# Second attention of a two-layer kernel: another order of scores, value products and turns on TensorE, with the second half of the scores read in two parts

## The chip, the cores and the metric

The kernel is written for one Trainium2 chip and runs on its 8 cores at once. Each core takes two of the 16 sequences and needs nothing from the others. The metric is device time in microseconds (us) of the slowest core. Engines are named as the profile names them: PE (TensorE, matrix products), DVE (VectorE), ACT (ScalarE), POOL (GpSimd) and SP (SyncE, which issues transfers).

## The reference

Two layers, each an attention over a context of 1601 rows followed by a mixture of experts, with layer norms ahead. The change lies in the second attention:

```python
kv = context @ Wkv                      # context: 16 x 1601 x 128
k, v = jnp.split(kv, 2, axis=-1)
q = x @ Wq                              # x: 16 x 256 x 128, 16 heads of 64
dots = jnp.einsum('bhnd,bhmd->bhnm', q, k) * SCALE
dots = dots - (1.0 - mask.astype(jnp.float32))[:, None, :, None] * MASK_NEG
attn = jax.nn.softmax(dots, axis=-1)
out = jnp.einsum('bhnm,bhmd->bhnd', attn, v)
return out.reshape(b, n, h * d) @ Wout + bout
```

The mask is per query row here, so it is added to a whole row of scores.

## The kernel before

The second attention (`cross_attention_1`) works on 32 units per core: unit d is one pair of heads (8 pairs), one tile of 128 queries (2 tiles) and one sequence (2 sequences). A unit's two heads are i = 0 and 1. Per unit these things happen, each on one engine:

- **scores(d, half)**, PE: the keys are cut into chunks c = 0 to 3 of 512, 512, 512 and 65 columns. Half 0 makes chunks 0 and 1, half 1 makes chunks 2 and 3, for both heads, each in three f16 passes. The tensor `score` has two PSUM banks per head, so both halves of every unit use the same banks.
- **take**, DVE: adds the mask, writes the scores to an SBUF row `e` of 1601 columns and keeps the least value of what it read (the scores are negated). It counts `s_sub`, for which PE waits before it writes the banks again. **least_of** joins the leasts of the halves.
- **exp**, ACT, over the whole row, with the sum; **reciprocal**, DVE; **normalise**, POOL.
- **t** (turns), PE: 13 transposes per head in four jobs; the results are copied to `eT` by ACT (five of a unit's eight jobs) or DVE (three).
- **pv** (value products), PE: `eT` times V; ACT copies the result out.

Beside them run jobs that make what later units need: **k** (K of one pair, four chunks, scaled by ACT and split by POOL into two f16 parts), **q** (split by ACT and DVE) and **v** (13 row tiles per sequence and half, copied by DVE). All jobs but scores share four PSUM banks in turn: a job waits until the job four places ahead of it has been copied out.

Every engine runs through the same list of steps, so the list sets the order on each of them. PE, DVE and ACT take the parts of a step that are theirs, in the list's order; ACT runs exp(s) at the end of step s; POOL normalises unit s-1 at the start of step s and then splits the step's K. DVE runs the two reciprocals of unit s-1 in step s behind the first entry's takes. The list of step s before:

```python
return [*half[0], *most, *pv, *v, *k, *other, *half[1], *first, *second]   # pv of s-2, turns of s-1
```

K of pair n is made in steps 2n-3 and 2n-2 (that of pair 1 whole in step 0), q in step 2n-3. Steps 29 to 31 have no k, q or v. `project` multiplies by Wout at the end, into the score banks.

Of the kernel before, what the change touches and what calls it, by code (L numbers as in the profile page):

```python
# [26 lines left out]
P = 128  # L27
# [9 lines left out]
K_RING = 4  # L37
# [1356 lines left out]
def cross_attention_1(nc, sh, a, B, SQ):  # L1394
# [24 lines left out]
    SLOTS, BANKS, QPAIRS = 4, 4, 4  # L1419
    TB = BANK // P  # L1420
    assert 2 * DH == P and B == 2 and QT == 2 and INNER == 2 * BANK and NC == 4 and HP == 8 and K_RING == 4
# [11 lines left out]
    for n in range(1, PAIRS1):  # L1433
        b, p = divmod(n, HP)
        extra[max(0, QT * n - 3)].append(("q", b, p))

        for c in range(NC):
            extra[0 if n == 1 else QT * n - 3 + c // 2].append(("k", b, p, c))
    extra[U + 1].append(("y", 0))

    def step(s):

        first, second = ([("t", s - 1, i, c) for c in range(NC)] if 1 <= s <= UNITS else [] for i in range(2))
        pv = [("pv", s - 2)] if s >= 2 else []
# [19 lines left out]
    with ExitStack() as ctx:  # L1464
        def sb(name, shape, dt=F32):
            return ctx.enter_context(nc.sbuf_tensor("a1_" + name, shape, dt))
# [11 lines left out]
        least2 = [sb(f"least2_{i}", [P, 2]) for i in range(SLOTS)]  # L1478
# [44 lines left out]
        def taken(i, half):  # L1523

            return score[:, 2 * BANK * i:2 * BANK * i + (SK - 2 * BANK if half else 2 * BANK)]
# [29 lines left out]
        def _(pe):  # L1555
# [249 lines left out]
        def _(dve):  # L1805
# [37 lines left out]
            def take(d, i, half):  # L1843

                b, _, q = unit(d)
                u = 2 * d + i
                if i == 0:
                    dve.wait_ge(s_score, 2 * d + half + 1)
                if half == 0 and d >= 2:

                    dve.wait_ge(s_filled, jobs.filled(("t", d - 2, i, NC - 1)))
                w = slice(0, 2 * BANK) if half == 0 else slice(2 * BANK, SK)
                nc.vector.tensor_scalar(e[u % SLOTS][:, w], taken(i, half), sh.mask_fill[:, b * QT + q:b * QT + q + 1], None,  # L1853
                                        ALU.add, ALU.min, accum_out=least2[u % SLOTS][:, half:half + 1]).then_inc(s_sub, 1)
# [401 lines left out]
```

## Time and profile before

| | |
|---|---|
| median of 3 runs | 636.38 us (636.06 to 637.16) |
| the profiled execution | 637.67 us; span of its slowest core (core 1) 635.9 us |
| spans of the cores | 631.5 to 635.9 us |
| PE busy, share of the span | 597.5 us, 94% |
| DVE, ACT, POOL busy | 448.4 us (71%), 458.6 us (72%), 298.7 us (47%) |
| second attention on core 1 | about 257 to 598 us |

The span is the time from the first to the last instruction of a core. Shares are averages over four stages with different limits; only the stretch from about 257 to 598 us belongs to the second attention. A matmul's row is as long as its pipeline, so it overlaps the next row by 0.06 to 0.1 us: the time that a piece of work takes on PE is read from its start to the start of what follows.

### The profile page before, as it was taken

What the parts mean: (1) busy time and instruction counts of PE and PEld (TensorE: products, weight loads), DVE (VectorE), ACT (ScalarE), POOL (GpSimd) and SP (SyncE); (2) the same over time, 40 slices, a digit from 0 to 9 for tenths busy, and PEclk for the clock granted to TensorE, in tenths of its full rate; (3) what the DMA queues carried; (4) which work ended last, traced back from release to release, by engine and by line L of the source; (5) the groups of instructions that cost most, each with busy time, mean ns of one, the idle gap of its engine ahead of it and who ended that gap; (6) DMA issues with size and microseconds to landing.
All of it is one profiled execution on the core that took longest, in us unless ns stands there. A gap on an engine that the chain in (4) does not pass through costs nothing. (4 is left out here: it accounts for less than half of the span.)

```text
span 635.9 us, 15470 instructions; the slowest of 8 cores (631.5 to 635.9 us)
## 1 busy us (share of the span) xinstructions
PE 597.5 (94%) x5602; PEld 362.7 (57%) x5602; DVE 448.4 (71%) x1084; ACT 458.6 (72%) x1308; POOL 298.7 (47%) x445
## 2 busy tenths in 40 slices
PE   7779999999999989699999999999999999999877
PEld 5433322442233355267777777777777777768635
DVE  3769999788888856576667676765767666665356
ACT  3769999899999975467767676665576767667434
POOL 1332215145345500375655747476676767643224
PEclk9999999999999999899999999999999999999879
DMA  7037721000000000000000001000000000000000
GB/s 186 15 78 148 233 54 26 15 15 1 2 2 2 2 2 26 13 1 3 2 2 2 2 2 34 3 1 2 2 2 6 18 23 2 2 1 3 2 0 18
DMA packets 19571, 15.08 MB, mean 24 GB/s; under 512 B 8052, under 2 KB 17015, under 8 KB 19368
## 3 DMA queue, kind: packets, MB, share of 16 engines
q1 hardware_dynamic: 19496, 14.09, 8.9%
q8 instruction: 45, 0.74, 0.5%
q14 instruction: 30, 0.25, 0.1%
HBM read 10.67 MB, written 0.26 MB: 17 GB/s over the span
## 5 line engine op out<-in xcount | busy, mean ns | idle before, releaser
L951 ACT ACTIVATE a_e<-a_score,a_neg_max 128x256 f32<-128x256 f32 (+1 forms) x416 | 189.4, 610 | 12.5 <-DVE a_neg_max L1059 12.3
L1853 DVE TENSOR_SCALAR_CACHE_REDUCE a_e<-a_score,mask_fill 128x577 f32<-128x577 f32 (+1 forms) x128 | 131.7, 1047 | 46.9 <-PE a_score L1630 46.9
L1797 POOL TENSOR_SCALAR a_e<-a_e,a_recip 128x1601 f32<-128x1601 f32 x64 | 102.0, 1604 | 119.2 <-DVE a_recip L1865 119.2
L1059 DVE TENSOR_REDUCE a_neg_max<-a_score 128x2 f32<-128x512 f32 (+1 forms) x208 | 132.2, 676 | 28.7 <-PE a_score L781 28.3
L951 ACT ACTIVATION_READ_ACCUMULATOR a_e<-a_score,a_neg_max 128x1 f32 (+1 forms) x416 | 130.1, 343 | 0.0
L1696 ACT ACTIVATE a_eT<-a_bank 128x512 f32<-128x512 f32 (+1 forms) x160 | 77.5, 533 | 44.3 <-PE a_bank L1594 44.2
L1703 ACT ACTIVATE a_e<-a_e,a_least 128x1601 f32<-128x1601 f32 x64 | 103.5, 1621 | 1.5 <-DVE a_least L1860 1.5
L1594 PE MATMUL a_bank<-ident,a_e 128*128 128x128 f32 (+1 forms) x832 | 99.3, 276 | 2.8 <-POOL a_e L1797 2.8
L1607 PE MATMUL a_bank<-a_eT,v 128*64 128x128 f32 (+1 forms) x1664 | 98.0, 274 | 0.7 <-DVE a_eT L1829 0.7
L1607 PEld LDWEIGHTS a_bank<-a_eT,v 128*64 128x64 f32 (+1 forms) x1664 | 90.2, 137 | 13.8 <-issue 12.7
L1594 PEld LDWEIGHTS a_bank<-ident,a_e 128*128 128x128 f32 (+1 forms) x832 | 89.6, 140 | 7.0 <-issue 4.1
L558 POOL TENSOR_TENSOR a_vn<-a_v,a_recip 128x32 f32<-128x32 f32 (+1 forms) x104 | 24.8, 238 | 128.7 <-DVE a_recip L1069 121.0
L1630 PE MATMUL a_score<-k,a_qT 64*128 64x512 f16 (+1 forms) x768 | 77.5, 335 | 5.5 <-DVE a_e L1853 5.0
L779 PE MATMUL a_score<-a_q_op,a_k_op 128*128 128x512 f16 (+1 forms) x208 | 80.2, 386 | 1.9 <-issue 1.4
L781 PE MATMUL a_score<-a_fillT,ident_bf 128*128 128x512 bf16 (+1 forms) x208 | 78.9, 379 | 0.0
L794 PE MATMUL a_attn_acc<-a_e,a_vn 128*32 128x256 f32 (+1 forms) x832 | 66.1, 391 | 2.8 <-POOL a_vn L558 1.8
L1756 POOL TENSOR_TENSOR k<-a_k_in,k 128x512 f16<-128x512 f32 (+1 forms) x60 | 56.9, 949 | 5.0
L1687 ACT ACTIVATE a_k_in<-a_bank 128x512 f32<-128x512 f32 (+1 forms) x60 | 28.8, 504 | 39.6 <-PE a_bank L1580 36.2
L779 PEld LDWEIGHTS a_score<-a_q_op,a_k_op 128*128 128x128 f16 (+1 forms) x208 | 20.2, 97 | 63.7 <-ACT a_e L951 34.7
L1829 DVE COPY a_eT<-a_bank 128x512 f32<-128x512 f32 (+1 forms) x96 | 49.7, 550 | 8.1 <-PE a_bank L1594 7.2
L1630 PEld LDWEIGHTS a_score<-k,a_qT 64*128 64x128 f16 x768 | 30.3, 95 | 42.8 <-issue 8.8
L794 PEld LDWEIGHTS a_attn_acc<-a_e,a_vn 128*32 128x32 f32 (+1 forms) x832 | 16.6, 108 | 40.6 <-issue 28.5
(258 smaller groups left out, 688.1 us busy)
## 6 DMA issues: line engine op xcount, KB each, us to landing
a_k_op<-a_k_parts SPq DMA_DIRECT2D x28, 100.1 KB, 2.2
a_mask_i<-in_mask_BxSxS_ik SPq DMA_DIRECT2D x3, 512.0 KB, 8.9
a_mask_i<-in_mask_BxSxS_ik SPq DMA_DIRECT2D x1, 1089.0 KB, 12.8
a_ctx_rows<-in_ctx SPq DMA_DIRECT2D x2, 512.0 KB
a_wkv_in<-in_L_xattn_Wkv SPq DMA_DIRECT2D x1, 1024.0 KB
a_mask_i<-in_mask_BxSxS_ik SPq DMA_DIRECT2D x1, 577.0 KB, 9.4
a_ctx_rows<-in_ctx SPq DMA_DIRECT2D x2, 256.0 KB, 5.1
a_wq_in<-in_L_xattn_Wq SPq DMA_DIRECT2D x1, 512.0 KB
```

The source lines that it names most:

```text
L779: nc.tensor.matmul(o, k_op[g][:, s0:s0 + r], q_op[g][:, 2 * half:2 * half + 2, :], start=True, stop=False)
L781: nc.tensor.matmul(o, sh.ident_bf[0:r, 0:r], fillT[0:r, t, :].unsqueeze(1).to_broadcast([r, 2, SQ]), start=False, stop=True).then_inc(s_sc ...
L794: mm = nc.tensor.matmul(attn_acc[32 * i:32 * i + 32, g % 2, :], vn[n % SLOTS][0:r, i, :], e[n % SLOTS][0:r, i, :], start=(t == 0), stop=(t ...
L951: ex = nc.scalar.activation(e[n % SLOTS][0:r, i, :], score[w % SCORES][0:r, i % 2, :], ACT.Exp, bias=neg_max[n % SLOTS][0:r, i:i + 1], acc ...
L1059: nc.vector.tensor_reduce(neg_max[n % SLOTS][0:r, w % 2 * 2:w % 2 * 2 + 2], score[w % SCORES][0:r, :, :], AX.X, ALU.max, negate=True).then ...
L1594: mm = nc.tensor.transpose(bk_[0:r, (t % 4) * P:(t % 4 + 1) * P], e[(2 * d + i) % SLOTS][:, s0:s0 + r], sh.ident[:, :])
L1607: mm = nc.tensor.matmul(bk_[DH * i:DH * (i + 1), 0:P], v[h // (H // 2)][0:r, t, h % (H // 2) * DH:(h % (H // 2) + 1) * DH], eT[d % 2][i][0 ...
L1630: mm = nc.tensor.matmul(taken(i, half)[:, at:at + r], qT[x][rows, n % QPAIRS, q * P:(q + 1) * P], kT[n % K_RING][y][rows, s0:s0 + r], star ...
L1696: nc.scalar.activation(dst, src, ACT.Copy).then_inc(s_emptied["act"], 1)
L1703: nc.scalar.activation(x, x, ACT.Exp, bias=least[u % SLOTS][:, 0:1], scale=-SCORE_SCALE, accum_out=total[u % SLOTS][:, 0:1]).then_inc(s_ex ...
L1797: nc.gpsimd.tensor_scalar(x, x, recip[u % SLOTS][:, 0:1], 1.0, ALU.mult, ALU.mult).then_inc(s_norm, 1)
L1853: nc.vector.tensor_scalar(e[u % SLOTS][:, w], taken(i, half), sh.mask_fill[:, b * QT + q:b * QT + q + 1], None, ALU.add, ALU.min, accum_ou ...
```

## The change

The list of a step is written anew, and one unit more is in flight: turns are those of unit s-2 (before s-1) and value products those of unit s-3 (before s-2), with 35 steps where there were 34. The order in a step is now scores half 0, pv, turns, scores half 1, and then k, q, v; where the step before had no k, q or v, pv goes ahead of scores half 0. K of pair n is made in steps 2n-2 and 2n-1, q in step 2n-2. Half 1 writes chunk 3 (65 columns) first, into the head's first bank, and chunk 2 into its second bank; DVE takes them as two parts with a count each, so scores(s+1, 0) waits for each of its two chunks on its own. `e` has 6 rows instead of 4, K 3 places instead of 4. A least of two is joined twice.

```diff
-K_RING = 4
+K_RING = 3
-    SLOTS, BANKS, QPAIRS = 4, 4, 4
+    SLOTS, BANKS, QPAIRS, TAKES = 6, 4, 3, 6
-    STEPS = UNITS + 2
+    STEPS = UNITS + 3
     for n, j in enumerate(v_left):
-        extra[2 + 2 * n].append(j)
+        extra[n // 2].append(j)
...
-        extra[max(0, QT * n - 3)].append(("q", b, p))
+        extra[max(0, QT * n - 2)].append(("q", b, p))
         for c in range(NC):
-            extra[0 if n == 1 else QT * n - 3 + c // 2].append(("k", b, p, c))
-    extra[U + 1].append(("y", 0))
+            extra[QT * n - 2 + c // 2].append(("k", b, p, c))
+    extra[U + 2].append(("y", 0))
...
-        first, second = ([("t", s - 1, i, c) for c in range(NC)] if 1 <= s <= UNITS else [] for i in range(2))
-        pv = [("pv", s - 2)] if s >= 2 else []
+        turns = [("t", s - 2, i, c) for i in range(2) for c in range(NC)] if 2 <= s < UNITS + 2 else []
+        pv = [("pv", s - 3)] if s >= 3 else []
...
-        most = [("project", 0, HP - 1)] if s == UNITS else []
-        return [*half[0], *most, *pv, *v, *k, *other, *half[1], *first, *second]
+        if s < 2:
+            return [*half[0], *q, *k, *v[:1], *half[1], *v[1:]]
+        if s == UNITS + 2:
+            return pv + [("project", HP - 1, HP)]
+        most = [("project", 0, HP - 1)] if s == UNITS + 1 else []
+        start = [*half[0], *pv] if s == 2 or extra[s - 1] else [*pv, *half[0]]
+        return [*most, *start, *turns, *half[1], *k, *q, *v, *y]
...
-                if d or half:
-                    pe.wait_ge(s_sub, 4 * d + 2 * half)
-                for s0, r in CH[2 * half:2 * half + 2]:
+                if half:
+                    pe.wait_ge(s_sub, TAKES * d + 2)
+                for c in (3, 2) if half else (0, 1):
+                    if d and not half:
+                        pe.wait_ge(s_sub, TAKES * d - 2 * (1 - c))
+                    s0, r = CH[c]
...
+                    if c == 3:
+                        mm.then_inc(s_tail, 1)
...
-            def take(d, i, half):
+            def take(d, i, part):
...
-                    dve.wait_ge(s_score, 2 * d + half + 1)
+                    dve.wait_ge(*((s_score, 2 * d + 1), (s_tail, d + 1), (s_score, 2 * d + 2))[part])
...
+                w = (slice(0, 2 * BANK), slice(3 * BANK, SK), slice(2 * BANK, 3 * BANK))[part]
...
+            def least_of_two(d, i):
+                x = least3[(2 * d + i) % SLOTS]
+                dve.wait_ge(s_sub, TAKES * d + 3 + i)
+                nc.vector.tensor_scalar(x[:, 1:2], x[:, 0:1], x[:, 1:2], 1.0, ALU.min, ALU.mult).then_inc(s_least2, 1)
...
                     if j[0] == "scores":
-                        for i in range(2):
-                            take(s, i, j[2])
-                            if j[2]:
+                        for part in (1, 2) if j[2] else (0,):
+                            for i in range(2):
+                                take(s, i, part)
+                        if j[2]:
+                            for i in range(2):
+                                least_of_two(s, i)
+                            for i in range(2):
                                 least_of(s, i)
-                    if j == todo[0] and 1 <= s <= UNITS:
+                    if 1 <= s <= UNITS and j == (todo[0] if s == UNITS else ("scores", s, 0 if s > 2 else 1)):
                         reciprocal(2 * s - 2)
                         reciprocal(2 * s - 1)
```

**Where instructions stand now, a step in full run.** PE in step 3 of the kernel before, from its q job to the end of its turns (`xnT,wq` is q, `k,a_qT` scores, `ident,a_e` turns):

```order
L1574 MATMUL a_bank<-xnT,wq_0 128x256 x2
L1574 MATMUL a_bank<-xnT,wq_1 128x256
L1630 MATMUL a_score<-k_0,a_qT 128x512 x2
L1630 MATMUL a_score<-k_1,a_qT 128x512 x2
L1630 MATMUL a_score<-k_0,a_qT 128x512 x2
L1630 MATMUL a_score<-k_0,a_qT 128x65 x2
L1630 MATMUL a_score<-k_1,a_qT 128x65 x2
L1630 MATMUL a_score<-k_0,a_qT 128x65 x2
L1594 MATMUL a_bank<-ident,a_e 128x128 x12
L1594 MATMUL a_bank<-ident,a_e 65x128
L1594 MATMUL a_bank<-ident,a_e 128x128 x12
L1594 MATMUL a_bank<-ident,a_e 65x128
```

PE in step 4 of the changed kernel, from its turns to its first k jobs (`ctx,wk`):

```order
L1600 MATMUL a_bank<-ident,a_e 128x128 x12
L1600 MATMUL a_bank<-ident,a_e 65x128
L1600 MATMUL a_bank<-ident,a_e 128x128 x12
L1600 MATMUL a_bank<-ident,a_e 65x128
L1639 MATMUL a_score<-k_0,a_qT 128x65 x2
L1639 MATMUL a_score<-k_1,a_qT 128x65 x2
L1639 MATMUL a_score<-k_0,a_qT 128x65 x2
L1639 MATMUL a_score<-k_0,a_qT 128x512 x2
L1639 MATMUL a_score<-k_1,a_qT 128x512 x2
L1639 MATMUL a_score<-k_0,a_qT 128x512 x2
L1586 MATMUL a_bank<-ctx_0_0,wk_0 128x512
L1586 MATMUL a_bank<-ctx_0_1,wk_0 128x512
```

The turns went ahead of scores half 1, whose 65 columns now come first, and k and q went from ahead of it to behind it.

**DVE in one step.** Before, from the takes of a half 0 to the copies of turns (`a_eT`), with what each row waits for:

```order
L1853 TENSOR_SCALAR a_e,a_least_2<-a_score,mask_fill 128x1024 [waits a1_bank_filled,a1_score_halves_ready]
L1853 TENSOR_SCALAR a_e,a_least_3<-a_score,mask_fill 128x1024 [waits a1_bank_filled]
L1865 RECIPROCAL a_recip<-a_total 128x1 [waits a1_exp_done] x2
L1815 SCALAR_TENSOR_TENSOR a_qT<-a_bank,a_qT 128x256 [waits a1_q_hi_ready,a1_bank_filled]
L1853 TENSOR_SCALAR a_e,a_least_2<-a_score,mask_fill 128x577 [waits a1_score_halves_ready]
L1860 TENSOR_SCALAR a_least<-a_least_2 128x1 [waits a1_score_halves_taken]
L1853 TENSOR_SCALAR a_e,a_least_3<-a_score,mask_fill 128x577
L1860 TENSOR_SCALAR a_least<-a_least_3 128x1 [waits a1_score_halves_taken]
L1829 COPY a_eT_0<-a_bank 65x128 [waits a1_bank_filled]
L1829 COPY a_eT_1<-a_bank 128x512 [waits a1_bank_filled] x2
```

The same stretch of the changed kernel, from the second take of a half 0:

```order
L1865 TENSOR_SCALAR a_e,a_least_5<-a_score,mask_fill 128x1024 [waits a1_bank_filled]
L1884 RECIPROCAL a_recip<-a_total 128x1 [waits a1_exp_done] x2
L1840 COPY a_eT_0<-a_bank 65x128 [waits a1_bank_filled]
L1840 COPY a_eT_1<-a_bank 128x512 [waits a1_bank_filled] x2
L1865 TENSOR_SCALAR a_e,a_least_4<-a_score,mask_fill 128x65 [waits a1_score_tails_ready]
L1865 TENSOR_SCALAR a_e,a_least_5<-a_score,mask_fill 128x65
L1865 TENSOR_SCALAR a_e,a_least_4<-a_score,mask_fill 128x512 [waits a1_score_halves_ready]
L1865 TENSOR_SCALAR a_e,a_least_5<-a_score,mask_fill 128x512
L1872 TENSOR_SCALAR a_least_4<-a_least_4 128x1 [waits a1_score_parts_taken]
L1872 TENSOR_SCALAR a_least_5<-a_least_5 128x1 [waits a1_score_parts_taken]
L1879 TENSOR_SCALAR a_least<-a_least_4 128x1 [waits a1_least_of_first_parts_ready,a1_score_parts_taken]
L1879 TENSOR_SCALAR a_least<-a_least_5 128x1 [waits a1_least_of_first_parts_ready,a1_score_parts_taken]
```

The copies of turns now stand ahead of the second half's takes, two takes became four, and both leasts are joined behind all four.

**PE at the start of the stage.** Step 0 before, from inside its four k jobs to scores half 1:

```order
L1580 MATMUL a_bank<-ctx_0_0,wk_0 128x512
L1580 MATMUL a_bank<-ctx_0_1,wk_0 128x512
L1580 MATMUL a_bank<-ctx_0_0,wk_1 128x512
L1580 MATMUL a_bank<-ctx_0_0,wk_0 128x65
L1580 MATMUL a_bank<-ctx_0_1,wk_0 128x65
L1580 MATMUL a_bank<-ctx_0_0,wk_1 128x65
L1574 MATMUL a_bank<-xnT,wq_0 128x256 x2
L1574 MATMUL a_bank<-xnT,wq_1 128x256
L1630 MATMUL a_score<-k_0,a_qT 128x512 x2
```

Step 0 of the changed kernel, from behind scores half 0 to scores half 1 (`wv,ctx` is a v job):

```order
L1580 MATMUL a_bank<-xnT,wq_0 128x256 x2
L1580 MATMUL a_bank<-xnT,wq_1 128x256
L1586 MATMUL a_bank<-ctx_0_0,wk_0 128x512
L1586 MATMUL a_bank<-ctx_0_1,wk_0 128x512
L1586 MATMUL a_bank<-ctx_0_0,wk_1 128x512
L1586 MATMUL a_bank<-ctx_0_0,wk_0 128x512
L1586 MATMUL a_bank<-ctx_0_1,wk_0 128x512
L1586 MATMUL a_bank<-ctx_0_0,wk_1 128x512
L1593 MATMUL a_bank<-wv_0,ctx_0_0 128x512
L1593 MATMUL a_bank<-wv_1,ctx_0_0 128x512
L1593 MATMUL a_bank<-wv_0,ctx_0_1 128x512
L1639 MATMUL a_score<-k_0,a_qT 128x65 x2
```

The q job went from behind four k jobs to ahead of two; the other two k jobs went to step 1, and v jobs fill in.

## Rows read from the trace of the kernel before

**Rows 1.** Busy us by stretch: length, PE, PEld, DVE, ACT, POOL; PEclk, DMA, GB/s.

```profile
300.00:540.00 240.00, 240.00 (x2612) 175.65 (x2610) 162.54 (x388) 159.64 (x286) 155.69 (x170) 1.00 0.03 7
```

**Rows 2.** Timeline of PE in full run: start us, us, instruction, count, [idle <-releaser].

```profile
280.95 0.82 PE L1587 MATMUL a_bank<-wv,ctx 128*128 128x512 f16 x3
281.61 0.90 PE L1580 MATMUL a_bank<-ctx,wk 128*128 128x512 f16 x6
282.45 0.91 PE L1630 MATMUL a_score<-k,a_qT 64*128 64x512 f16 x12
283.29 3.09 PE L1594 MATMUL a_bank<-ident,a_e 128*128 128x128 f32 x26
286.31 1.47 PE L1630 MATMUL a_score<-k,a_qT 64*128 64x512 f16 x12
287.71 3.06 PE L1607 MATMUL a_bank<-a_eT,v 128*64 128x128 f32 x52
290.70 1.47 PE L1580 MATMUL a_bank<-ctx,wk 128*128 128x512 f16 x6
292.00 0.49 PE L1574 MATMUL a_bank<-xnT,wq 128*128 128x256 f16 x3
```

**Rows 3.** Timeline of PE, start of the stage.

```profile
260.77 0.91 PE L1630 MATMUL a_score<-k,a_qT 64*128 64x512 f16 x12
266.23 2.74 PE L1630 MATMUL a_score<-k,a_qT 64*128 64x512 f16 x12 [4.54 <-DVE a_e L1853]
...
273.43 3.19 PE L1594 MATMUL a_bank<-ident,a_e 128*128 128x128 f32 x26 [0.96 <-POOL a_e L1797]
```

**Rows 4.** Timeline of DVE, start of the stage.

```profile
264.03 0.42 DVE L1815 SCALAR_TENSOR_TENSOR a_qT<-a_bank,a_qT 128x256 f16<-128x256 f32 x1 [3.31 <-ACT a_qT L1678]
...
269.01 1.28 DVE L1853 TENSOR_SCALAR_CACHE_REDUCE a_e<-a_score,mask_fill 128x1024 f32<-128x1024 f32 x1 [2.59 <-PE a_score L1630]
...
270.22 1.28 DVE L1853 TENSOR_SCALAR_CACHE_REDUCE a_e<-a_score,mask_fill 128x1024 f32<-128x1024 f32 x1
```

**Rows 5.** Busy time by stretch: the granted PE clock behind the long wait.

```profile
266.20:269.60 3.40, 3.38 (x14) 1.01 (x15) 0.80 (x2) 2.60 (x4) 0.00 (x0) 0.51 0.00 0
```

**Rows 6.** Groups by shape, 256 to 590 us: count, busy us, mean ns, idle before.

```profile
L1853 DVE TENSOR_SCALAR_CACHE_REDUCE a_e<-a_score,mask_fill 128x577 f32<-128x577 f32 x64 | 52.0, 813 | 18.9 <-PE a_score L1630 18.9
...
L1829 DVE COPY a_eT<-a_bank 128x512 f32<-128x512 f32 x62 | 41.4, 685 | 2.8 <-PE a_bank L1594 2.0
...
L1860 DVE TENSOR_SCALAR a_least<-a_least 128x1 f32<-128x1 f32 x64 | 13.7, 214 | 2.3
...
L1829 DVE COPY a_eT<-a_bank 65x128 f32<-65x128 f32 x31 | 8.6, 279 | 1.0 <-PE a_bank L1594 1.0
```

**Rows 7.** Timeline of POOL in one step: two normalisings, last piece of a K split.

```profile
320.21 3.19 POOL L1797 TENSOR_SCALAR a_e<-a_e,a_recip 128x1601 f32<-128x1601 f32 x2 [3.13 <-DVE a_recip L1865]
...
325.54 0.31 POOL L1756 TENSOR_TENSOR k<-a_k_in,k 128x65 f16<-128x65 f32 x1
```

**Rows 8.** Timeline of ACT in one step: copies of turns, the two exps.

```profile
323.45 1.58 ACT L1696 ACTIVATE a_eT<-a_bank 128x512 f32<-128x512 f32 x3 [0.81 <-PE a_bank L1594]
...
326.05 1.62 ACT L1703 ACTIVATE a_e<-a_e,a_least 128x1601 f32<-128x1601 f32 x1
...
329.19 0.19 ACT L1703 ACTIVATION_READ_ACCUMULATOR a_e<-a_e,a_least 128x1 f32 x1
```

**Rows 9.** Timeline of PE, end of the stage.

```profile
566.01 1.47 PE L1630 MATMUL a_score<-k,a_qT 64*128 64x512 f16 x12
...
571.93 3.19 PE L1594 MATMUL a_bank<-ident,a_e 128*128 128x128 f32 x26 [0.62 <-POOL a_e L1797]
575.06 1.47 PE L1630 MATMUL a_score<-k,a_qT 64*128 64x512 f16 x12
...
587.23 3.06 PE L1607 MATMUL a_bank<-a_eT,v 128*64 128x128 f32 x52
590.22 3.09 PE L1594 MATMUL a_bank<-ident,a_e 128*128 128x128 f32 x26
```

More of the change, by code:

```diff
@@ L1418, in cross_attention_1 @@
     PAIRS1 = B * HP
-    SLOTS, BANKS, QPAIRS = 4, 4, 4
+    SLOTS, BANKS, QPAIRS, TAKES = 6, 4, 3, 6
     TB = BANK // P
-    assert 2 * DH == P and B == 2 and QT == 2 and INNER == 2 * BANK and NC == 4 and HP == 8 and K_RING == 4
-    STEPS = UNITS + 2
+    assert 2 * DH == P and B == 2 and QT == 2 and INNER == 2 * BANK and NC == 4 and HP == 8 and K_RING == 3
+    STEPS = UNITS + 3
     extra = {s: [] for s in range(STEPS)}
@@ L1477, in cross_attention_1 @@
         e = [sb(f"e{i}", [P, SK]) for i in range(SLOTS)]
-        least2 = [sb(f"least2_{i}", [P, 2]) for i in range(SLOTS)]
+        least3 = [sb(f"least3_{i}", [P, 3]) for i in range(SLOTS)]
         least = [sb(f"least{i}", [P, 1]) for i in range(SLOTS)]
@@ L1521, in unit, with score_of @@
             return b, r // QT, r % QT
-        def taken(i, half):
-            return score[:, 2 * BANK * i:2 * BANK * i + (SK - 2 * BANK if half else 2 * BANK)]
+        def score_of(i, c):
+            at = 2 * BANK * i + (0, BANK, BANK, 0)[c]
+            return score[:, at:at + CH[c][1]]
         def wait_emptied(eng, job):
@@ L1628, in scores @@
                             rows = slice(DH * i, DH * (i + 1))
-                            at = s0 - 2 * BANK * half
-                            mm = nc.tensor.matmul(taken(i, half)[:, at:at + r], qT[x][rows, n % QPAIRS, q * P:(q + 1) * P],
+                            mm = nc.tensor.matmul(score_of(i, c), qT[x][rows, n % QPAIRS, q * P:(q + 1) * P],
                                                   kT[n % K_RING][y][rows, s0:s0 + r], start=(m == 0), stop=(m == 2))
+                    if c == 3:
+                        mm.then_inc(s_tail, 1)
                 mm.then_inc(s_score, 1)
@@ L1847, in take @@
                 if i == 0:
-                    dve.wait_ge(s_score, 2 * d + half + 1)
[L1849 to L1854, printed above, removed]
+                    dve.wait_ge(*((s_score, 2 * d + 1), (s_tail, d + 1), (s_score, 2 * d + 2))[part])
+                if part == 0 and d >= 3:
+                    dve.wait_ge(s_filled, jobs.filled(("t", d - 3, i, NC - 1)))
+                src = (score[:, 2 * BANK * i:2 * BANK * (i + 1)], score_of(i, 3), score_of(i, 2))[part]
+                w = (slice(0, 2 * BANK), slice(3 * BANK, SK), slice(2 * BANK, 3 * BANK))[part]
+                nc.vector.tensor_scalar(e[u % SLOTS][:, w], src, sh.mask_fill[:, b * QT + q:b * QT + q + 1], None,
+                                        ALU.add, ALU.min, accum_out=least3[u % SLOTS][:, part:part + 1]).then_inc(s_sub, 1)
+            def least_of_two(d, i):
+                x = least3[(2 * d + i) % SLOTS]
+                dve.wait_ge(s_sub, TAKES * d + 3 + i)
+                nc.vector.tensor_scalar(x[:, 1:2], x[:, 0:1], x[:, 1:2], 1.0, ALU.min, ALU.mult).then_inc(s_least2, 1)
             def least_of(d, i):
-                dve.wait_ge(s_sub, 4 * d + 3 + i)
                 u = 2 * d + i
-                x = least2[u % SLOTS]
-                nc.vector.tensor_scalar(least[u % SLOTS][:, :], x[:, 0:1], x[:, 1:2], SCORE_SCALE,
+                x = least3[u % SLOTS]
+                dve.wait_ge(s_sub, TAKES * d + 5 + i)
+                dve.wait_ge(s_least2, u + 1)
+                nc.vector.tensor_scalar(least[u % SLOTS][:, :], x[:, 1:2], x[:, 2:3], SCORE_SCALE,
                                         ALU.min, ALU.mult).then_inc(s_least, 1)
```

9 lines of the change are left out of this document (5 added, 4 removed).

## Prediction

> **What bounds the kernel now.** I read the page first: PE is busy for 94% of the span and no other engine for more than 72%, but these are means over four stages. So I went to the busy time by stretch. In 240 us of the second attention PE is busy for 240.00 us, DVE for 163, ACT for 160, at a granted clock of 1.00 [rows 1]. The reader should see that PE alone sets the pace in full run and that nothing there waits that a new order could shorten. The change takes no matmul away. What it can gain or lose therefore lies where PE does wait: the timeline of PE at the start [rows 3] and at the end [rows 9] of the stage, and any wait that the new order brings into the full run.
>
> From the starts in the timeline [rows 2] I read what each piece costs on PE: scores half 0 (s0) 1.40 us, pv 2.99, turns 3.02, scores half 1 (s1) 0.84, k chunks 0 and 1 1.30, k chunks 2 and 3 0.84, v 0.66, q 0.43 (its row of 0.49 less the usual overlap of 0.06). A step without k, q, v is 1.40 + 2.99 + 0.84 + 3.02 = 8.25 us.
>
> **The order in full run: 0.** The same pieces stand in a step before and now. What could differ is the seam between two kinds. One new seam is already in the trace: at the end of the stage turns follow pv directly, and pv still takes 590.22 - 587.23 = 2.99 us [rows 9], as it does ahead of k [rows 2]. Turns to scores was a seam before. Scores to k replaces scores to turns, and k to scores stays. A step with k jobs has five changes of kind, now as before, one without them four.
>
> **The start: a gain of 2.5 us.** Before, unit 0's s1 begins at 260.77 and takes 0.84; the next scores begin at 266.23, and the row names DVE after 4.54 us of idleness [rows 3]. DVE was late because q stands behind four k jobs: it idled 3.31 us for ACT's part of q until 264.03 [rows 4], with unit 0's second takes queued behind. These scores then take 2.74 us instead of 1.47, at a granted clock of 0.51 [rows 3, 5], that is at 1.2 GHz after an idle PE. A further 0.96 us is waited for POOL ahead of the first turns [rows 3]. Now q stands ahead of two k jobs, so this wait is gone. I follow the new order with prices for DVE of 1.21 us from one 1,024-column take to the next [rows 4], and, since 1,024 columns take 1.28 us and 577 take 0.81 [rows 4, 6], 1.05 ns per column: 0.68 us for 512 columns and 0.21 for 65, back to back.
> - s1(0) starts at 260.77 as before (it waits for the same takes) and ends at 261.6; a v job; s0(1) starts at 262.4. Its chunk 1 needs all takes of unit 0: DVE does q's second part (0.35), a v copy (0.6), two tails, two of 512 columns from 260.6 on, so PE goes on at 263.5, a wait of 0.5.
> - k chunks 2 and 3, v: PE is at s1(1) at 265.7. DVE, with leasts and a v copy first, ends the takes of s0(1) at 267.1: a wait of 1.4. Then s1, v, and s0(2) with a wait of 0.2: PE wants the first turns at 270.35.
> - The reciprocals of unit 0 stand behind unit 1's second takes, until 270.3. POOL needs 3.19 / 2 = 1.6 us per head [rows 7], so the turns start at 272.1: a wait of 1.75.
> - POOL then does the second head and the two K chunks, 5.64 us in all from 320.21 to 325.85 in the row before [rows 7], so until 276.0 here, and s1(2) needs that K: it starts at 276.1 instead of 275.1. In this time ACT's exps hold back copies of turns too, for no longer.
> - From there PE runs through: pv(1) starts at 289.4 after a first wait of 0.27 (below). By 290.70, where the kernel before has just ended pv(1) [rows 2], that kernel had done one pv more, but one s0, one s1 and three v fewer: 1.40 + 0.84 + 2.0 - 2.99 = 1.25 us. Equal work at 289.4 - 1.25 = 288.15 against 290.7: 2.55, say 2.5 us gained.
>
> **New waits in full run: a loss of 1.35 us.** Scores (s+1, 0) stood behind the turns, 3.02 us, which covered the takes. Now only k, q, v stand between s1(s) and s0(s+1). Let E be the start of s1. DVE first copies the last turn, from about E + 0.1 (0.69 long, 0.62 to the next [rows 6]), then takes two tails (0.42) and two parts of 512 (1.36): E + 2.5, with the hand-over E + 2.6. PE reaches chunk 1 after s1, the k jobs and half of s0: with k chunks 2 and 3 alone at 0.84 + 0.84 + 0.65 = E + 2.33, a wait of 0.27; with k chunks 0, 1 and q at E + 3.2; with one v more at E + 3.0: no wait. Steps 3, 5, 7, 9, 27 and 29 have k chunks 2 and 3 alone; step 3 is in the start, so 5 x 0.27 = 1.35.
> The price of a 65-column take is not in the trace. From below nothing shows less than 0.21 (a 128x1 operation lasts 0.214 [rows 6]); from above the 577 columns give 0.81 [rows 6]. I take 0.28 long, since a 65x128 copy out of PSUM lasts 0.279 [rows 6].
> The Trainium skill ("VectorE: DVE Perf Modes", the section on the TRN2 errata) speaks against such parts: small tiles pay a fixed cost each, and it advises 512 elements or more. By its formula for PSUM, 120 cycles plus the columns at 0.96 GHz, a tail is 0.19 us, an estimate; two tails would make the chain 0.04 shorter, and the sum, by the factor of rival 3, 0.4 us better.
>
> **The end: a loss of 2.6, a gain of 2.4 us.** Before, three steps without k, q, v waited for POOL's normalising: 575.06 - 566.01 = 9.05 against 8.25, so 0.8 each, with POOL named [rows 9]: 2.4. With a unit more in flight the weights are ready a step earlier, and these go. What is late next is ACT: it can copy turns only after exp. The two joins and a least put exp at E + 3.1, and two exps take 3.33 [rows 8]: ACT is free at E + 6.4, copies pv's result, and frees the first bank of turns at E + 7.3, others 0.49 apart ((1.58 - 0.60) / 2 [rows 8]). PE needs that bank for its fifth job of turns. In a step with k jobs the turns start at E + 6.3 and need it at E + 7.8: covered by 0.5 us. In step 31 they start at 0.84 + 2.99 + 1.40 = E + 5.2 and end at 8.9 instead of 8.25: 0.6 lost. In step 32, with pv alone ahead, they start at E + 3.8 and end at 8.8 instead of 6.8: 2.0 lost. The last two units are as before.
>
> **Edits at nothing.** Least joins and two more takes per unit: DVE has some 77 of 240 us free [rows 1]. Later k, q and rings of 3: POOL ends a K split some 3 us before PE needs it, and the pair three back is long scored; without that cover a split costs up to the 2.5 us that chunks 2 and 3 take (5.64 - 3.19 [rows 7]).
>
> **Sum.** -2.5 + 1.35 + 2.6 - 2.4 = -0.95, say 1.0 us less. Against the profiled execution's own 637.67 that gives 636.7; the median lies 1.3 us under that execution, so 636.38 - 1.0 = 635.4. Measurement of this kernel can tell about 0.2% (1.27 us) from no change: this is within it.
>
> **Rivals.**
> 1. The waits in the odd steps do not show (DVE's last copy of turns lies earlier than I have it, by 0.27): 635.4 - 1.35 = 634.0. For it: PE's order there is tight by less than my hand-overs. Against it: each of them is read from a row.
> 2. The clock falls in the new start too. PE idles 1.4 and 1.75 us there within 7 us, while the rows show half the clock lost after 4.54 us [rows 3, 5]; what lies between is not settled by them. The turns at 272 would run at 1.2 GHz, part of it under the wait for K: 0.9 us, 636.3. The Trainium skill ("TensorE: Matmul & The Clock Gate", What's actually happening) says that the throttled clock is the default and activity releases it; the trace agrees at 266.2 us with 0.51.
> 3. Slower: DVE's chain behind s1 is longer by x, since a tail pays nearer to what 577 columns pay, or each of the new dependent operations waits. Then chunk 1 is late by x in five steps, the start by about 3x and the end by 2x: 10x. It breaks even at x = 0.1, is slower by over 0.2% from x = 0.23 (0.11 per tail), and at x = 0.4 gives 639.4; the upper bound of a tail (0.81) gives x = 1.06 and more than 10 us. Against it: the copy of 65 columns at 0.279.
>
> **Chances.** The sum 0.5 (634.6 to 636.2, of it 0.18 faster than 0.2%, 0.32 not), rival 1 0.2 (faster), rival 2 0.14 (same), rival 3 0.16 (slower; 0.02 of it same). Together faster 0.38, same 0.48, slower 0.14. The range 633.3 to 637.8 takes in rivals 1 and 2 and rival 3 up to x = 0.24.
>
> **What would show it.** Right: after the start PE has no idle row over 0.3 us until step 31; the first turns wait for POOL near 272 us; PE waits for DVE at scores half 0 in steps 5, 7, 9, 27, 29; and in step 32 turns wait about 2 us for ACT. Wrong: a 65-column take over 0.35 us, waits of scores in every step, a stretch at half clock near 272, or turns in mid-stage that wait for ACT.

## The result, and the profile of the changed kernel

| | before | changed |
|---|---|---|
| median of 8 runs each | 636.17 us | 635.13 us |
| ratio, 95% interval | | 0.9974 (0.9962 to 0.9986) |
| the profiled execution | 637.67 us | 633.08 us |
| span of its slowest core | 635.9 us (core 1) | 631.3 us (core 2) |
| median span of its cores | 632.4 us | 630.6 us |
| second attention, first scores row to the last `project` matmul | 341.0 us | 338.7 us |
| from that matmul to the core's end | about 35.8 us in seven of eight cores, 38.2 in the slowest | 36.6 to 37.0 us in six of eight cores, 35.8 in two |

The change makes the kernel faster by 0.26%, that is 1.65 us by the ratio (0.9 to 2.4 by its interval) and 1.0 by the medians. Two disturbed runs of the changed kernel, of 658 and 720 us, count in its median and not in the ratio, which makes a part of the difference. The stage that was changed takes 338.65 to 338.77 us on all cores of the profiled execution, 2.2 us less than before on seven of them (core 0 took 340.5 before); that execution is the fastest of its eight.

The share of PE on the page is unchanged:

```profile
PE 595.1 (94%) x5602; PEld 355.0 (56%) x5602; DVE 465.4 (74%) x1276; ACT 459.8 (73%) x1308; POOL 299.7 (47%) x445
```

Busy time by stretch, as in [rows 1, 5] (core 2; length, PE, PEld, DVE, ACT, POOL; PEclk, DMA, GB/s):

```profile
262.00:266.00 4.00, 2.71 (x19) 0.81 (x15) 4.00 (x10) 2.91 (x3) 0.86 (x1) 1.00 0.00 0
266.00:272.00 6.00, 4.14 (x35) 1.90 (x36) 5.99 (x21) 3.91 (x7) 2.63 (x2) 1.00 0.01 1
...
300.00:540.00 240.00, 240.00 (x2629) 171.64 (x2627) 173.88 (x525) 161.71 (x288) 156.77 (x171) 1.00 0.03 7
```

In full run PE is busy for all of the 240 us, as before. DVE has 11 us more to do there, for the takes in parts and their joins, and has the room. In the start of the stage the granted clock is 1.00, where it was 0.51 [rows 5].

The timeline of PE, start of the stage and first steps in full run, answers to [rows 2, 3]. This core enters the stage 0.80 us earlier than the one shown of before (255.91 against 256.71); add that to compare:

```profile
259.98 0.91 PE L1639 MATMUL a_score<-k,a_qT 64*128 64x65 f16 x12 [0.22 <-DVE a_e L1865]
...
262.66 0.82 PE L1639 MATMUL a_score<-k,a_qT 64*128 64x512 f16 x6 [0.26 <-DVE a_e L1865]
...
266.24 0.91 PE L1639 MATMUL a_score<-k,a_qT 64*128 64x65 f16 x12 [1.26 <-DVE a_e L1865]
...
271.12 1.61 PE L1600 MATMUL a_bank<-ident,a_e 128*128 128x128 f32 x13 [1.61 <-POOL a_e L1808]
273.00 1.72 PE L1600 MATMUL a_bank<-ident,a_e 128*128 128x128 f32 x13 [0.27 <-ACT a_eT L1707]
275.08 0.91 PE L1639 MATMUL a_score<-k,a_qT 64*128 64x65 f16 x12 [0.37 <-POOL k L1767]
...
285.07 0.91 PE L1639 MATMUL a_score<-k,a_qT 64*128 64x65 f16 x12
285.92 0.91 PE L1586 MATMUL a_bank<-ctx,wk 128*128 128x512 f16 x6
286.76 1.63 PE L1639 MATMUL a_score<-k,a_qT 64*128 64x512 f16 x12
288.32 3.06 PE L1613 MATMUL a_bank<-a_eT,v 128*64 128x128 f32 x52
```

The wait of 4.54 us is gone; in its place, and of the 0.96 for POOL [rows 3], stand six smaller ones. In full run no row has an idle time, yet one has a wait: s0 at 286.76 takes 1.56 us to the next row, where it takes 1.40 in a step with more k jobs. PE waits in the middle of that row, for 0.16 us: pairs of its matmuls start 0.21 to 0.22 us apart, but chunk 1 starts at 287.56, 0.36 us behind the last pair of chunk 0. From there on s0 has this length, 1.55 to 1.56 us, behind steps 3, 5, 7, 9, 27 and 29 and nowhere else. A group's row shows idle time ahead of it, and not within it, and the wait counts as busy: there the row's length has to be compared.

DVE in the same step (timeline):

```profile
285.07 0.69 DVE L1840 COPY a_eT<-a_bank 128x512 f32<-128x512 f32 x1 [0.21 <-PE a_bank L1600]
285.68 0.28 DVE L1865 TENSOR_SCALAR_CACHE_REDUCE a_e<-a_score,mask_fill 128x65 f32<-128x65 f32 x1
...
286.75 0.74 DVE L1865 TENSOR_SCALAR_CACHE_REDUCE a_e<-a_score,mask_fill 128x512 f32<-128x512 f32 x1
```

And the takes by shape over the stage (256 to 590 us), as in [rows 6]:

```profile
L1865 DVE TENSOR_SCALAR_CACHE_REDUCE a_e<-a_score,mask_fill 128x512 f32<-128x512 f32 x64 | 45.4, 746 | 0.2
...
L1865 DVE TENSOR_SCALAR_CACHE_REDUCE a_e<-a_score,mask_fill 128x65 f32<-128x65 f32 x64 | 15.4, 279 | 0.1
```

A tail lasts 279 ns, and the next take starts 0.20 us behind its start. The end of the stage on PE, which answers to [rows 9], and ACT at that place, which answers to [rows 8]:

```profile
569.01 3.46 PE L1600 MATMUL a_bank<-ident,a_e 128*128 128x128 f32 x26
572.41 0.91 PE L1639 MATMUL a_score<-k,a_qT 64*128 64x65 f16 x12
...
576.24 1.53 PE L1600 MATMUL a_bank<-ident,a_e 128*128 128x128 f32 x12
578.92 0.32 PE L1600 MATMUL a_bank<-ident,a_e 128*65 128x128 f32 x1 [1.15 <-ACT a_outT L1723]
...
580.98 3.29 PE L1567 MATMUL a_score<-w_out,a_outT 128*128 128x128 f32 x28
```

```profile
577.00 1.62 ACT L1714 ACTIVATE a_e<-a_e,a_least 128x1601 f32<-128x1601 f32 x1
...
578.61 0.25 ACT L1723 ACTIVATE a_outT<-a_bank 128x128 f32<-128x128 f32 x1
578.77 1.55 ACT L1707 ACTIVATE a_eT<-a_bank 128x512 f32<-128x512 f32 x3
```

The turns of step 32 take 580.98 - 576.24 = 4.74 us instead of the 3.02 of a step in full run. The copy that frees their bank is ready to go, but stands on ACT behind the second exp, and starts as soon as that is done. POOL's waits of 0.62 [rows 9] are gone.

What lies behind the stage: the same stretch on two cores of the changed kernel, by busy time.

```profile
core 1: us, PE busy (x) PEld busy (x) DVE busy (x) ACT busy (x) POOL busy (x), PEclk, DMA share, GB/s
597.00:601.00 4.00, 3.65 (x16) 1.54 (x15) 2.40 (x6) 1.89 (x3) 2.68 (x2) 1.00 0.00 0
...
core 2: us, PE busy (x) PEld busy (x) DVE busy (x) ACT busy (x) POOL busy (x), PEclk, DMA share, GB/s
597.00:601.00 4.00, 4.00 (x14) 1.87 (x13) 1.77 (x11) 2.29 (x4) 1.73 (x2) 0.62 0.00 0
```

And PE's timeline behind the last `project` row, on core 2:

```profile
596.91 2.72 PE L105 MATMUL f_ybank<-w_gu 128*128 128x512 f16 x6 [1.99 <-PEq L1467]
```

Between this stage and the next PE idles 1.99 us on every core of both kernels. In the profiled execution of the kernel before, one core of eight (its slowest) then ran at half clock for a while and needed 2.4 us more for the rest; in that of the changed kernel six did, and need 0.8 to 1.2 us more. On those six cores a part of the stage's gain is lost again. For the time, which is that of the slowest core, this is not shown: in these two executions the slowest core's stretch behind the stage is 38.2 us before and 36.6 after, and the stage's 2.2 us lie within the interval of the time.

### The profile page after: what moved, and what is told of

The parts are those of the page before. It is cut to its first block and busy times, and to the rows that moved or that the text cites. A ratio compares the mean times of both kernels' runs of the same rounds, so it can differ in the third digit from the quotient of the medians.

```text
span 631.3 us, 15730 instructions; the slowest of 8 cores (629.5 to 631.3 us)
## 1 busy us (share of the span) xinstructions
PE 595.1 (94%) x5602; PEld 355.0 (56%) x5602; DVE 465.4 (74%) x1276; ACT 459.8 (73%) x1308; POOL 299.7 (47%) x445
## 5 line engine op out<-in xcount | busy, mean ns | idle before, releaser
L1865 DVE TENSOR_SCALAR_CACHE_REDUCE a_e<-a_score,mask_fill 128x1024 f32<-128x1024 f32 (+2 forms) x192 | 138.2, 769 | 12.9 <-PE a_score L1639 12.6
L1840 DVE COPY a_eT<-a_bank 128x512 f32<-128x512 f32 (+1 forms) x96 | 53.2, 556 | 71.3 <-PE a_bank L1600 68.0
L1613 PEld LDWEIGHTS a_bank<-a_eT,v 128*64 128x64 f32 (+1 forms) x1664 | 90.2, 137 | 13.8 <-issue 11.9
L1765 POOL TENSOR_SCALAR k<-a_k_in 128x512 f16<-128x512 f32 (+1 forms) x60 | 31.5, 525 | 70.8 <-ACT a_k_in L1698 70.8
L1698 ACT ACTIVATE a_k_in<-a_bank 128x512 f32<-128x512 f32 (+1 forms) x60 | 28.6, 503 | 38.6 <-PE a_bank L1586 37.9
L1639 PEld LDWEIGHTS a_score<-k,a_qT 64*128 64x128 f16 x768 | 25.1, 94 | 39.1 <-issue 11.9
```

Of the source, the lines that this page charges most:

```text
L1613: mm = nc.tensor.matmul(bk_[DH * i:DH * (i + 1), 0:P], v[h // (H // 2)][0:r, t, h % (H // 2) * DH:(h % (H // 2) + 1) * DH], eT[d % 2][i][0 ...
L1639: mm = nc.tensor.matmul(score_of(i, c), qT[x][rows, n % QPAIRS, q * P:(q + 1) * P], kT[n % K_RING][y][rows, s0:s0 + r], start=(m == 0), st ...
L1865: nc.vector.tensor_scalar(e[u % SLOTS][:, w], src, sh.mask_fill[:, b * QT + q:b * QT + q + 1], None, ALU.add, ALU.min, accum_out=least3[u ...
```

## The experiments

**What was in question.** My theory: the gain is the start, q ahead of two K chunks instead of behind four; the new order in full run costs little and the end costs as much as it saves. The rival that mattered most: the gain is the new order itself, with its parts and waits. The first three kernels take these apart; the others follow from them. The stage time below is measured as in the table above, in the profiled execution of each; ratios are against the kernel before, run on the same chip.

**1. Only the start: the kernel before, with q ahead of k in its first two steps.**

```diff
+        if s < 2:
+            return [*half[0], *other, *k, *half[1], *first, *second]
         ...
         return [*half[0], *most, *pv, *v, *k, *other, *half[1], *first, *second]
```

> The kernel before with one edit: in steps 0 and 1 the q job goes ahead of the k jobs; everything else (two takes, turns of the unit before, four K places) stays. Theory: the gain at the start comes from q no longer standing behind four K copies, so scores half 0 of unit 1 wait about 2.0 us where they waited 4.54, PE keeps its full clock, and the second attention, from its first scores to its last projection, shortens from 340.96 us to about 337.7: ratio to before about 0.995. Rival: the start gains through the unit more in flight or the parts taken singly; then this edit gives less than 1 us, ratio 0.9985 to 1.0005.

Measured: ratio 0.9968 (0.9958 to 0.9978), where I had 0.995. The stage took 337.6 to 337.7 us in six cores and 338.5 and 338.9 in two. Two cores at the same place, by the timeline of PE; core 1, then core 5:

```profile
263.21 1.47 PE L1632 MATMUL a_score<-k,a_qT 64*128 64x512 f16 x12 [1.91 <-DVE a_e L1855]
```

```profile
263.57 2.74 PE L1632 MATMUL a_score<-k,a_qT 64*128 64x512 f16 x12 [1.91 <-DVE a_e L1855]
```

The wait is 1.91 us where it was 4.54 [rows 3], and the order of jobs in two steps is worth as much as the whole change. I had expected PE to keep its full clock: on two cores, core 5 among them, it did not. The first pv starts 19.16 us behind the first scores on core 5 and 17.89 on core 1. So some 1.3 us of what the kernel before loses at the start is the clock. The time fell by less than most cores' stage (2.0 us against 3.3): the slowest core of this execution is core 5, whose own stage is only 2.1 us shorter than before.

**2. The new order without the parts: half 1 taken whole, one wait for both chunks.**

```diff
-    SLOTS, BANKS, QPAIRS, TAKES = 6, 4, 3, 6
+    SLOTS, BANKS, QPAIRS, TAKES = 6, 4, 3, 4
-                for c in (3, 2) if half else (0, 1):
-                    if d and not half:
-                        pe.wait_ge(s_sub, TAKES * d - 2 * (1 - c))
+                for c in CHUNKS[half]:                 # ((0, 1), (2, 3))
+                    if d and c == 0:
+                        pe.wait_ge(s_sub, TAKES * d)
...
-                        for part in (1, 2) if j[2] else (0,):
-                            for i in range(2):
-                                take(s, i, part)
+                        for i in range(2):
+                            take(s, i, j[2])
```

> The changed kernel with the second half scored and taken whole again (two takes per head, one wait for both chunks), the new order of the step kept. Theory: the parts matter only in the six steps with k chunks 2 and 3 alone, where scores half 0 come 1.68 us behind the start of half 1 and the whole takes end about 2.3 us behind it: a wait of about 0.6 us in place of 0.16, and some more at the start; the stage is 2 to 3 us longer than that of the changed kernel (338.72), about 341, ratio to before 1.000 to 1.002. Rival: the parts cost what they save (two more takes and two joins per unit); the stage is 338 to 339, ratio 0.997.

Measured: ratio 1.0131 (1.0115 to 1.0146), 645.05 us; stage 348.6 us. PE, an odd step, then an even one; below it DVE in the odd step (timelines):

```profile
286.78 0.91 PE L1641 MATMUL a_score<-k,a_qT 64*128 64x512 f16 x12
...
289.69 1.47 PE L1641 MATMUL a_score<-k,a_qT 64*128 64x512 f16 x12 [1.15 <-DVE a_e L1865]
...
299.93 1.47 PE L1641 MATMUL a_score<-k,a_qT 64*128 64x512 f16 x12 [0.18 <-DVE a_e L1865]
```

```profile
286.77 0.69 DVE L1840 COPY a_eT<-a_bank 128x512 f32<-128x512 f32 x1 [0.21 <-PE a_bank L1600]
287.73 0.82 DVE L1865 TENSOR_SCALAR_CACHE_REDUCE a_e<-a_score,mask_fill 128x577 f32<-128x577 f32 x1 [0.27 <-PE a_score L1641]
...
288.72 0.81 DVE L1865 TENSOR_SCALAR_CACHE_REDUCE a_e<-a_score,mask_fill 128x577 f32<-128x577 f32 x1
```

I had the sign and missed the size: 10 us more than the changed kernel, where I had 2 to 3. I had put the two takes back to back from the end of DVE's copy. The rows show that a whole take starts only when s1 is all written (287.73, 0.27 us after the copy), and that the takes start 0.99 us apart, with a least between: both are read by 289.53, some 0.45 us later than I had it, and PE goes on 0.16 us behind that. In even steps, where I had no wait, there are 0.18 us, and some steps with v jobs wait 0.5. Over the stage the group of scores on PE waits 13.8 us for DVE where it waits 1.7 in the changed kernel:

```profile
L1641 PE MATMUL a_score<-k,a_qT 64*128 64x512 f16 (+1 forms) x768 | 76.3, 331 | 14.9 <-DVE a_e L1865 13.8 <-POOL k L1767 0.7 <-DVE a_qT L1826 0.4
```

```profile
L1639 PE MATMUL a_score<-k,a_qT 64*128 64x512 f16 (+1 forms) x768 | 77.5, 331 | 2.5 <-DVE a_e L1865 1.7 <-POOL k L1767 0.4 <-DVE a_qT L1826 0.4
```

(The first row is of the kernel without parts, the second of the changed one.) So, with experiment 1, the parts bring nothing against the order before, but the new order can't do without them. Two things change with them. A part is read while the next chunk is still being made: in the changed kernel the tails' takes start at 285.68, ahead of the end of s1 at 285.92, and all takes end 2.4 us behind the start of s1 instead of 2.8. And chunk 0 of the next scores no longer waits for the last of them. From the start of s1 to the end of the next s0 it is 3.25 us in the changed kernel (285.07 to 288.32) and 4.31 here (286.78 to 291.09). Of these 1.06 us some 0.3 go by the earlier end of the takes and 0.7, half of s0, by chunk 0; that split is worked out from the rows, and no kernel separates the two.

**3. pv ahead of scores half 0 in the steps behind a step with k chunks 2 and 3 alone.**

```diff
-        start = [*half[0], *pv] if s == 2 or extra[s - 1] else [*pv, *half[0]]
+        short = s > 2 and all(j[0] == "k" for j in extra[s - 1])
+        start = [*pv, *half[0]] if short else [*half[0], *pv]
```

> The changed kernel with value products ahead of scores half 0 also behind steps with k chunks 2 and 3 alone. Theory: the wait of 0.16 us for takes in each of six such steps goes and nothing takes its place, since DVE and ACT have room: the stage is 0.8 to 1.0 us shorter than 338.72, ratio to before about 0.996. Rival: scores come 3 us later there, so DVE's takes fall into the turns and copies of turns come late: new waits of turns for DVE, stage 339 or more.

Measured: ratio 0.9981 (0.9972 to 0.999); stage 339.2 us, 0.5 longer than the changed kernel's. My theory failed, and the rival held. PE's timeline in the step:

```profile
289.81 1.47 PE L1640 MATMUL a_score<-k,a_qT 64*128 64x512 f16 x12
291.20 3.31 PE L1601 MATMUL a_bank<-ident,a_e 128*128 128x128 f32 x26
294.45 0.91 PE L1640 MATMUL a_score<-k,a_qT 64*128 64x65 f16 x12
```

s0 takes 1.39 us again, and the turns 3.25 instead of 3.02: DVE's two takes of s0 now run from 291.32 to 293.81, inside the turns, and its copies of the turns stand behind them. The wait of 0.16 went one place on and became 0.23.

**4. The end: most of `project` ahead of the turns of step 32.**

```diff
+        if s == UNITS:
+            return [*pv, ("project", 0, HP - 2), *turns]
-        most = [("project", 0, HP - 1)] if s == UNITS + 1 else []
+        most = [("project", HP - 2, HP - 1)] if s == UNITS + 1 else []
```

> The changed kernel with six of the seven early pairs of the last projection moved ahead of the turns of step 32, where PE waits for ACT. Theory: 2.8 us of projection fill the time in which ACT still does exp, so the waits inside these turns (1.8 us) go; value products of unit 30 then come 0.5 us behind the turns and wait about 0.3 us for the last copy. Stage about 1.4 us shorter than 338.72, that is 337.3; ratio to before about 0.995. Rival: the wait only moves to the value products of units 30 and 31; stage 338.5 to 339.

Measured: ratio 0.9939 (0.9927 to 0.9952), 633.22 us; stage 337.24 to 337.36 us on all cores, 1.4 shorter as expected. PE's timeline:

```profile
576.54 2.95 PE L1569 MATMUL a_score<-w_out,a_outT 128*128 128x128 f32 x24
579.32 3.04 PE L1602 MATMUL a_bank<-ident,a_e 128*128 128x128 f32 x26
582.20 0.61 PE L1569 MATMUL a_score<-w_out,a_outT 128*128 128x128 f32 x4
583.08 3.06 PE L1615 MATMUL a_bank<-a_eT,v 128*64 128x128 f32 x52 [0.28 <-DVE a_eT L1842]
```

The turns run without a wait once 2.8 us of work that needs nothing of ACT stand ahead of them. Together with ACT's rows of the changed kernel above, that shows ACT's exps as the cause of the 1.7 us in step 32. The Trainium skill ("TensorE: Matmul & The Clock Gate", the table at its head) calls ScalarE's queue strictly first in, first out; the copy at 578.61 in the changed kernel, right behind the exp, agrees.

**5. The changed kernel with the old start: K of pair 1 whole in step 0, k ahead of q.**

```diff
-            extra[QT * n - 2 + c // 2].append(("k", b, p, c))
+            extra[0 if n == 1 else QT * n - 2 + c // 2].append(("k", b, p, c))
...
-            return [*half[0], *q, *k, *v[:1], *half[1], *v[1:]]
+            return [*half[0], *k, *q, *v[:1], *half[1], *v[1:]]
```

> The changed kernel with one part undone: in step 0 all four k jobs of pair 1 go ahead of its q job, as before; the rest stays. Theory: DVE again waits for ACT's part of q behind four K copies (until about 263.5 us), unit 0's second takes end 2 us later, PE idles some 2.5 us more ahead of scores half 0 of unit 1 and may lose its full clock: the stage is 2 to 4 us longer than 338.72, and the ratio to before goes back to 1.000 to 1.003. Rival: the unit in flight more makes the start robust, and the stage stays below 339.5, ratio 0.997 to 0.998.

Measured: ratio 1.0031 (1.0019 to 1.0044); stage 342.1 to 342.7 us, 3.4 to 4.0 longer than the changed kernel's. PE's timeline on the slowest core, and the clock behind the wait:

```profile
264.77 0.82 PE L1639 MATMUL a_score<-k,a_qT 64*128 64x512 f16 x6 [2.44 <-DVE a_e L1865]
...
269.69 1.63 PE L1639 MATMUL a_score<-k,a_qT 64*128 64x65 f16 x12 [1.35 <-DVE a_e L1865]
```

```profile
266.00:270.00 4.00, 2.53 (x17) 0.79 (x19) 4.00 (x12) 3.34 (x4) 0.00 (x0) 0.60 0.00 0
```

With the old start the change is a loss. The granted clock fell on all eight cores in this stretch, where it fell on none in the changed kernel's profiled execution.

**6 and 7. What is left.** Kernel 6 is kernel 4 with every q job a step earlier, to cover the 0.16 us of the odd steps. Kernel 7 is kernel 6 with unit 1's exps on ACT moved from ahead of unit 0's turns to behind its third copy of them, and unit 0's reciprocals ahead of unit 1's second takes.

```diff
-        extra[max(0, QT * n - 2)].append(("q", b, p))
+        extra[max(0, QT * n - 3)].append(("q", b, p))          # 6
...
+                        if j == ("t", 0, 0, 2):                # 7, ACT
+                            exp(1, 0)
+                            exp(1, 1)
-                if s < UNITS:
+                if s < UNITS and s != 1:
...
-                    if 1 <= s <= UNITS and j == (todo[0] if s == UNITS else ("scores", s, 0 if s > 2 else 1)):
+                    if 1 <= s <= UNITS and j == (todo[0] if s == UNITS else ("scores", s, 1 if s == 2 else 0)):
```

> The changed kernel with six pairs of the last projection ahead of the turns of step 32, and with q of a pair one step earlier, so that steps with k chunks 2 and 3 have 0.43 us more between the two scores. Theory: chunk 1 of scores half 0 is wanted 0.43 us later there and the waits of 0.16 us go, while steps with k chunks 0 and 1 have 1.30 us left, enough; the stage is 0.8 to 1.0 us shorter than with the projection alone (337.27): 336.4; ratio to before 0.9925. Rival: as with value products moved ahead, another engine's order gives the time back (q's second part lies on DVE between leasts and the next takes): 337.2 or more.

> As the one before, and at the start the reciprocals of unit 0 go ahead of unit 1's second takes and ACT does unit 1's exps behind its first three copies of unit 0's turns. Theory: the first turns no longer wait 1.6 us for POOL nor 0.3 us for ACT, and the K split by POOL is ready earlier; unit 1's exps come 2 us later, which the unit more in flight covers: the stage is about 1.2 us shorter than the one before, about 335.2; ratio 0.991. Rival: the exps that were moved hold copies of the second head's turns, and scores wait for K as before: gain under 0.4 us.

Measured, 6: ratio 0.9955 (0.9942 to 0.9968), stage 337.1 us in five cores and 337.7 in three, so 0.2 less than kernel 4 and not the 0.9 that I expected. Kernel 6's PE timeline, core 3:

```profile
271.01 1.61 PE L1602 MATMUL a_bank<-ident,a_e 128*128 128x128 f32 x13 [1.61 <-POOL a_e L1810]
...
278.59 3.06 PE L1615 MATMUL a_bank<-a_eT,v 128*64 128x128 f32 x52
```

Five of six waits went (s0 is back at 1.40 us; step 29 has no q job that could come earlier), 0.8 us. But the q job that moved into step 1 delays unit 1's takes, with the reciprocals behind them: the first pv starts 23.72 us after the stage's first scores (254.87) where it was 23.11 in kernel 4 with the same work ahead of it, so 0.6 us are given back. On the three cores of 337.7 us the clock fell at the first turns.

Measured, 7: ratio 0.9937 (0.9924 to 0.995), 631.66 us; stage 336.0 us on every core, the shortest of all and 1.1 less than kernel 6, where I had 1.2. By its ratio it can't be told from kernel 4.

```profile
269.59 3.34 PE L1602 MATMUL a_bank<-ident,a_e 128*128 128x128 f32 x26
...
275.61 0.82 PE L1588 MATMUL a_bank<-ctx,wk 128*128 128x512 f16 x3 [1.08 <-ACT a_eT L1709]
276.36 1.47 PE L1641 MATMUL a_score<-k,a_qT 64*128 64x512 f16 x12
277.76 3.06 PE L1615 MATMUL a_bank<-a_eT,v 128*64 128x128 f32 x52
```

The first turns have no wait at all now; 1.08 us for ACT's copies behind the moved exps come in their place, and pv starts 22.63 us after the first scores (255.13).

**Stage and time side by side**, each against the kernel before (stage: most cores' value less 340.97; time: ratio less one, times the median of before that belongs to it, 636.17, 636.87 for kernels 1 to 4, or 636.06 for 5 to 7):

| kernel | stage, us | time, us |
|---|---|---|
| changed | -2.2 | -1.7 |
| 1 only the start | -3.3 | -2.0 |
| 2 no parts | +7.6 | +8.3 |
| 3 pv ahead | -1.8 | -1.2 |
| 4 project early | -3.7 | -3.9 |
| 5 old start | +1.2 | +2.0 |
| 6 q a step earlier | -3.9 | -2.9 |
| 7 start mended | -5.0 | -4.0 |

The two differ by up to 1.3 us, either way. The intervals of the times reach 0.6 to 1.0 us to either side, so that the stage lies outside them only in kernels 1, 6 and 7, by 0.1 to 0.7 us. In kernels 1 and 6 the slowest core is one on which the clock fell at the start: its own stage is 2.1 and 3.2 us shorter than before, near to the time. The stretch behind the stage takes 35.7 to 38.6 us in these profiles, by the core and by whether PE runs at half clock in it. What share of the differences it makes is not shown: only the profiled executions have rows, and no kernel filled the seam's 1.99 us.

## Why the prediction was right

The time, 635.13 us, is 0.3 under the predicted 635.4, by a sum that was off by more than that. Its terms, with 0.80 us added to the start times of the changed kernel's rows:

- **The order in full run, 0.** Right: pv takes 2.99 us and turns 3.02 in the changed kernel too, from start to start. The 240.00 busy us of 240.00 would not have shown it, in either kernel, since a wait inside a row counts as busy; the kernel before has none, s0 takes 1.40 us in all its steps from 286 us on until the end of the stage.
- **The start, 2.5 gained.** Right in its cause and its size. Units 0 to 2 went as followed: s1(0) at 260.8 (predicted 260.77), a wait of 0.26 (0.5), s1(1) at 267.0 after a wait of 1.26 (267.1, 1.4), the first turns at 271.9 after 1.61 for POOL (272.1, 1.75), s1(2) at 275.9 (276.1). pv(1) starts at 289.1 instead of 289.4, which makes the gain 2.8. Experiments 1 and 5 show it to be q's place. Some 1.3 of it is the clock that no longer falls (s0 of 1.47 us and not 2.74).
- **New waits in the odd steps, 1.35 lost.** Right in kind, too large: 0.16 each and not 0.27, so 0.8 in five steps. The chain went as priced but for one hand-over: DVE's last copy starts with s1 itself (285.07, where I had E + 0.1). The tail's price, the row that was missing, came out as taken: 0.279 us long, against 0.28 from the 65-column copy [rows 6]. The Trainium skill ("VectorE: DVE Perf Modes", the TRN2 errata) would have had 0.19, an estimate by its formula; that is short of the row's 0.279, and near to the 0.20 from the start of one tail to the next, which is what counts in the chain. Its advice against small tiles, given there for sources in SBUF, is outweighed in this order: two more takes per unit and their joins cost DVE 11 us in 240, for which it has the room, and without the parts PE loses 10.
- **The end, 2.6 lost and 2.4 gained.** Right: step 31 loses 0.4 (0.6), step 32 1.7 (2.0), and POOL's three waits are gone. ACT's rows and experiment 4 show ACT as the cause.
- **The sum.** The terms as measured, -2.8 + 0.8 + 2.1 - 2.4, give -2.3, and the stage shows -2.2. I had -1.0: three terms were off by 0.3 to 0.6 us, all the same way. The time, -1.0 by the medians and -1.65 by the ratio (-2.4 to -0.9), can't tell my sum from the stage's -2.2, so the agreement to 0.3 us owes something to chance. My sum also had no term for the stretch behind the stage, where six cores of the profiled execution lost 0.8 to 1.2 us to the clock; whether that is why the time came out nearer to my sum is not shown.
- **Rivals.** 1, no wait in the odd steps: wrong as a mechanism, the waits are there at 0.6 of their price; its time of 634.0 would have fitted the stage. 2, the clock falls in the new start: not in the changed kernel's profiled execution, on any core; the other executions have no rows. It is near, though: kernel 6, with the same 1.61 us wait for POOL, lost the clock there on three cores, and kernel 1, after 1.91 us, on two. 3, a longer chain of DVE: wrong, the tail has its price; experiment 2 shows how steep that side is, since a wait of 1.15 us in place of 0.16 in six odd steps, and 0.18 to 0.51 in others, with a longer start, cost 10 us in all.

What the prediction did not say is that its largest term has little to do with the new order. The new order and the parts together bring no gain of their own: the changed kernel's stage is 1 us longer than that of kernel 1, which has the old order and only the q job moved. By time the two can't be told apart (0.9974 and 0.9968).

## What to carry to other kernels

Where one engine is busy for all of a stage's middle, look for the gain where the stage fills and drains: there an order decides, and a few lines moved in the first two steps were worth the whole change. Price each moved piece by what stands behind it in the queue of the engine that serves it, in order, as q behind four K chunks on ACT, or a copy behind two exps. And when a stage is shortened, read the rest of the span too: what follows may run at another clock and give part back.

## What the runs showed of the hardware

- **PE's clock after short idle times is not decided by one row's length.** On cores of one kernel with the same idle rows the granted clock fell on some and not on others: after 1.61 us on none of eight (changed kernel, kernels 3 and 4) or three (kernel 6), after 1.91 on two (kernel 1), after 1.99 on one (before) or six (changed); after 2.44 (kernel 5) and 4.54 (before) it fell on all eight. Where it fell to half ahead of s0, s0 took up to 2.74 us instead of 1.47. What decides it between those was not tried.
- **A take in four instructions can end earlier than one in two.** Two takes of 65 and two of 512 columns end 2.4 us behind the start of s1 (287.49 against 285.07), two of 577 columns 2.8 (289.53 against 286.78).
- **A take's row is longer than its share of the engine.** The 65-column take is 0.28 us long and the next one starts 0.20 us behind its start; with 512 columns it is 0.75 and 0.67 or 0.68, with 1,024 columns 1.28 and 1.21.
